# Cluster layer: values stored tile by tile, third convolution evicted sorted by offset, spread values half by half, fillers at the group norm

## The diff under test

Five edits, all in the cluster layer. The values are stored by tile, each as soon as it is evicted, and the load waits for all seven stores. ScalarE evicts xh so that the positions of one quarter with the same offset j lie together (seven runs of 112); a tile that holds the border of two quarters takes two activations, so ten in place of seven, and the products then read contiguous columns. The spread's products run over all j of half 0, then of half 1, and each half is evicted by ScalarE and VectorE in turns, where ScalarE had half 0 and VectorE half 1. Fillers are put ahead of the two group norm products (2 each), the first value product (1) and the first transpose (2).

```diff
@@ -95,7 +95,7 @@
 IMAGE_WAIT, NORM_WAIT = 2, 1
 BAND_WAIT, CENTRE_WAITS, MASK_WAIT = 5, (1, 1, 2, 2), 9
 SPREAD_WAIT, TURN_WAIT = 25, 14
-PRODUCT_WAIT = 1
+PRODUCT_WAIT, MOMENTS_WAIT, VALUE_WAIT = 1, 2, 2
 
 
 class Banks:
@@ -818,7 +818,7 @@
     keys += ["centre_rows"] + [("vt", g) for g in range(GH)]
     keys += ["score", "square", "feat_centre", "centre3", "centre_cols", "centre_norm", "dot"]
     keys += [("simt", 0), ("simt", 1), "count", "feat_sum"]
-    keys += [("spread", half, j) for j in range(J) for half in range(2)]
+    keys += [("spread", half, j) for half in range(2) for j in range(J)]
     for stage, c in NORM_BEHIND:
         keys += [("w2", c)] if stage == "last" else norm_keys(stage, c)
     return keys
@@ -879,8 +879,15 @@
             return bass.AP(dram.tensor, dram.offset, [(J * GC, NP), (N1 * GC, G), (1, J * GC)])
 
         def positions(tile, q, j):
-            a = tile[0:C, q * N1 + j:q * N1 + j + 1]
-            return bass.AP(a.tensor, a.offset, [a.ap[0], (J, NP)])
+            return tile[0:C, q * N1 + j * NP:q * N1 + (j + 1) * NP]
+
+        def by_offset(c):
+
+            cuts = [c * CH, *(q * N1 for q in range(1, 4) if c * CH < q * N1 < (c + 1) * CH), (c + 1) * CH]
+            for a, b in zip(cuts, cuts[1:]):
+                q, p = a // N1, a % N1 // J
+                yield (xh[0:C, q * N1:(q + 1) * N1].rearrange("c (j p) -> c j p", p=NP)[:, :, p:p + (b - a) // J],
+                       ps(("xh", c))[0:C, a - c * CH:b - c * CH].rearrange("c (p j) -> c j p", j=J))
 
         with nc.Block(no_gpsimd_drain=True) as block:
             @block.gpsimd
@@ -910,8 +917,8 @@
                 sp.dma_start(selections[:, :], consts["select"]).then_inc(select_loaded, 16)
                 for c in range(NCH):
                     moved(sp, ("val", c))
-                sp.dma_start(s.val_dram, val[0:C, :]).then_inc(val_stored, 16)
-                sp.wait_ge(val_stored, 16)
+                    sp.dma_start(s.val_dram[:, c * CH:(c + 1) * CH], val[0:C, c * CH:(c + 1) * CH]).then_inc(val_stored, 16)
+                sp.wait_ge(val_stored, 16 * NCH)
                 sp.dma_start(valn[:, :, :, :].rearrange("p g j c -> p g (j c)"),
                              by_position(s.val_dram)).then_inc(valn_loaded, 16)
                 for c in range(NCH):
@@ -936,12 +943,15 @@
 
             @block.tensor
             def _(pe):
-                group_norm_tensor(nc, s, pe, take, ps, filled)
-                group_norm_bias(nc, s, pe, take, ps, filled, weights)
+                group_norm_tensor(nc, s, pe, take, ps, filled, MOMENTS_WAIT)
+                group_norm_bias(nc, s, pe, take, ps, filled, weights, MOMENTS_WAIT)
+                take(pe, ("val", 0))
+                stay_warm(nc, s, ps(("val", 0)), 1)
 
                 def whole(m, w):
                     for c in range(NCH):
-                        take(pe, (m, c))
+                        if (m, c) != ("val", 0):
+                            take(pe, (m, c))
                         nc.tensor.matmul(ps((m, c))[0:C, 0:CH], w, s.x_rows[0:C + 1, c * CH:(c + 1) * CH],
                                          start=True, stop=True).then_inc(filled((m, c)), 1)
 
@@ -973,9 +983,12 @@
                                             start=(m == 0), stop=(m == M - 1))
                 last.then_inc(filled("centre_rows"), 1)
 
+                take(pe, ("vt", 0))
+                stay_warm(nc, s, ps(("vt", 0)), VALUE_WAIT)
                 pe.wait_ge(valn_loaded, 16)
                 for g2 in range(GH):
-                    take(pe, ("vt", g2))
+                    if g2:
+                        take(pe, ("vt", g2))
                     for i in range(4):
                         g, half = 2 * g2 + i // 2, i % 2
                         n = (4 - half) * GC
@@ -1077,8 +1090,8 @@
                 moved(pe, ("simt", 0))
                 moved(pe, ("simt", 1))
 
-                for j in range(J):
-                    for half in range(2):
+                for half in range(2):
+                    for j in range(J):
                         key = ("spread", half, j)
                         if half or j:
                             take(pe, key)
@@ -1115,7 +1128,10 @@
                                      ps("conv_centre")[0:GC, 0:G * M], ACT.Identity, bias=k["bc1"][:, :],
                                      scale=4.0 / N1).then_inc(emptied("conv_centre"), 1)
                 for c in range(NCH):
-                    copy(("xh", c), xh[0:C, c * CH:(c + 1) * CH], ps(("xh", c))[0:C, 0:CH])
+                    full(act, ("xh", c))
+                    for out, in_ in by_offset(c):
+                        last = nc.scalar.activation(out, in_, ACT.Copy)
+                    last.then_inc(emptied(("xh", c)), 1)
                 for g2 in range(0, GH, 2):
                     full(act, ("vt", g2))
                     src = ps(("vt", g2))[:, 0:4 * NP].rearrange("p (g h n) -> p g h n", g=2, h=2)
@@ -1142,7 +1158,7 @@
                     n = min(J, 4 * t + 4) - 4 * t
                     copy(("simt", t), simt[:, 4 * t:4 * t + n, :], ps(("simt", t))[0:G * M, 0:n * NP].rearrange(
                         "p (j n) -> p j n", n=NP))
-                for half, j in [(0, j) for j in range(J)]:
+                for half, j in [(half, j) for half in range(2) for j in range(half, J, 2)]:
                     key = ("spread", half, j)
                     copy(key, valn[:, GH * half:GH * (half + 1), j, :],
                          ps(key)[0:NP, 0:GH * GC].rearrange("p (g c) -> p g c", c=GC))
@@ -1273,7 +1289,7 @@
                 moved(dve, "feat_sum")
                 nc.vector.scalar_tensor_tensor(out=cen3m[:, :, :], in0=cen3m[:, :, :], scalar=counts[:, 1:2],
                                                in1=own, op0=ALU.mult, op1=ALU.mult).then_inc(out_ready, 1)
-                for half, j in [(1, j) for j in range(J)]:
+                for half, j in [(half, j) for half in range(2) for j in range(1 - half, J, 2)]:
                     key = ("spread", half, j)
                     full(dve, key)
                     nc.vector.tensor_copy(valn[:, GH * half:GH * (half + 1), j, :],
```

## What the kernel has to compute

```python
x = x + _L0_conv_ref(_gn(x), ...)
x = x + _L1_conv_ref(_gn(x), ...)        # the layer of the change
...
def _L1_conv_ref(x, Wv, bv, Wf, bf, W1, b1, Wc, bc, W2, b2, sim_alpha, sim_beta):
    value, feature, xh = conv1x1(x, Wv, bv), conv1x1(x, Wf, bf), conv1x1(x, W1, b1)
    # heads of 24 channels, then quarters: b*16 groups of c=24, N=784 positions
    value = value.reshape(b, N, c)       # a reshape: 24 neighbours in memory are one position
    centers = adaptive_pool(xh, CW, CH)  # M=4 centres of each group
    feature = fmap.reshape(b, N, c)
    centers = conv1x1(centers, Wc, bc).reshape(b, M, c)
    sim0 = softmax(centers @ swapaxes(value, -2, -1), axis=-2)
    centers = sim0 @ feature
    ...
    cn, xn = normalised centers, xh.reshape(b, c, N) swapped and normalised
    sim = sigmoid(sim_beta + sim_alpha * einsum('bmc,bnc->bmn', cn, xn))
    mask = one-hot of argmax(sim, axis=1); sim = sim * mask
    out = (einsum('bnc,bmn->bmc', feature, sim) + centers_feature) / (mask.sum(-1) + 1.0)
    out = einsum('bmc,bmn->bnc', out, sim)   # the spread
    return conv1x1(out, W2, b2)
```

## The kernel as it stood

| | value |
|---|---|
| median of 3 runs | 540.98 us |
| profiled execution, its own time | 540.17 us |
| span of its slowest core (core 7) | 538.4 us |
| spans of the 8 cores | 527.9 to 538.4 us |
| mean granted TensorE clock of the dies | 0.928, 0.924 |
| busy in the span: PE, VectorE, ScalarE, GpSimd | 464.8, 288.3, 159.1, 52.6 us |

### Profiler output for the unedited kernel

One profiled execution on the slowest core, in us unless ns is written; L12 is line 12 of the kernel. 1 busy time (PEld: TensorE's weight loads), 2 busy tenths in 40 slices (PEclk: granted clock), 3 DMA queues, 4 the chain that ended last, 5 costly groups with the idle time before them and its releaser, 6 DMA issues. The chain is left out here.

```text
span 538.4 us, 7415 instructions; the slowest of 8 cores (527.9 to 538.4 us)
## 1 busy us (share of the span) xinstructions
PE 464.8 (86%) x2813; PEld 357.9 (66%) x2813; DVE 288.3 (54%) x600; ACT 159.1 (30%) x320; POOL 52.6 (10%) x41
## 2 busy tenths in 40 slices
PE   2799989999999876597999997999799917889983
PEld 1398868767989544245968765866599915768651
DVE  3699899746955341642223219443133300898697
ACT  4510212210202120233410206134022300597395
POOL 6200440000000000051400000200000000021011
PEclk9999999999999988697575999799989966999998
DMA  8800001721264542126940150043766131000002
GB/s 226 286 2 1 0 1 43 191 58 55 61 173 121 145 118 76 51 89 196 293 196 0 51 129 2 14 174 153 195 135 146 42 92 41 1 2 1 1 14 78
DMA packets 33479, 49.19 MB, mean 91 GB/s; under 512 B 6164, under 2 KB 29124, under 8 KB 32516
## 3 DMA queue, kind: packets, MB, share of 16 engines
q1 hardware_dynamic: 28596, 45.92, 30.4%
q10 hardware_dynamic: 4848, 2.80, 1.8%
HBM read 30.39 MB, written 18.32 MB: 90 GB/s over the span
## 5 line engine op out<-in xcount | busy, mean ns | idle before, releaser
L512 PE MATMUL psum<-stream_high,wconv_high 128*98 128x392 f32 (+1 forms) x248 | 80.1, 323 | 0.8 <-DVE stream_low L736 0.8
L512 PE MATMUL psum<-stream_high,wconv_low 128*98 128x392 f32 (+1 forms) x248 | 79.3, 320 | 0.0
L512 PE MATMUL psum<-stream_low,wconv_high 128*98 128x392 f32 (+1 forms) x248 | 79.3, 320 | 0.0
L160 PE MATMUL psum<-small_consts 128*128 128x320 f32 x162 | 55.0, 493 | 24.5 <-PEq L2116 14.1
L160 PEld LDWEIGHTS psum<-small_consts 128*128 128x128 f32 x162 | 33.7, 216 | 39.5 <-issue 20.4
L553 PE MATMUL psum<-band,vt 112*32 112x336 f32 (+6 forms) x312 | 40.6, 642 | 7.5 <-DMA band<-image 7.5
L512 PEld LDWEIGHTS psum<-stream_high,wconv_high 128*98 128x98 f32 x248 | 40.8, 165 | 7.0 <-DVE stream_low L736 2.2
L512 PEld LDWEIGHTS psum<-stream_high,wconv_low 128*98 128x98 f32 x248 | 40.9, 165 | 3.9
L512 PEld LDWEIGHTS psum<-stream_low,wconv_high 128*98 128x98 f32 x248 | 40.9, 165 | 3.8
L553 PEld LDWEIGHTS psum<-band,vt 112*32 112x32 f32 x312 | 22.5, 132 | 24.5 <-issue 20.7
L1751 POOL CAST hq<-act 128x448 fp8e5<-128x448 f16 x14 | 10.1, 722 | 181.6 <-DVE act L1957 150.9
(11 more groups left out here) (265 smaller groups left out, 832.7 us busy)
## 6 DMA issues: line engine op xcount, KB each, us to landing
band<-image SPq DMA_DIRECT2D x30, 224.0 KB, 4.3
image<-prob SPq DMA_DIRECT2D x12, 392.0 KB, 4.3
turn<-rowf SPq DMA_DIRECT2D x6, 768.0 KB, 3.3
colin<-turn SPq DMA_DIRECT2D x12, 336.0 KB
m<-m_in SPq DMA_DIRECT2D x1, 3584.0 KB, 20.3
band<-image SPq DMA_DIRECT2D x12, 176.0 KB, 4.1
ma<-ma_in SPq DMA_DIRECT2D x1, 1856.0 KB, 24.7
band<-taps_in SPq DMA_DIRECT2D x1, 1372.0 KB, 13.6
```

What stands on the lines that cost most here:

```text
L160: nc.tensor.matmul(out[:, 0:WARM_COLS], s.k["ident"][:, :], s.small_consts[:, 0:WARM_COLS], start=True, stop=True)
L512: last = nc.tensor.matmul(ps(key)[0:2 * TAPS, 0:2 * pairs * QV], wconv[w][:, first:first + 2 * TAPS], rows if pairs == QC else rows[:, :, ...
```

## A guess before measuring

The prediction took one dependent chain in the cluster layer, alternating between TensorE, evictions and DRAM trips, to set the end. Gains of 2.4 + 0.6 + 0.6 + 3.4 + 0.5 = 7.5 us gave 533.5 us, range 529 to 538.5.

## Measured

Faster: a run takes 1.3% less time than it did.

The changed kernel took 535.15 us (median of 4 runs, 530.65 to 549.01), the kernel before 540.87. The ratio is 0.9865, with a 95% interval of 0.9828 to 0.9902: 1.35% faster, 7.3 us by the ratio (the ends of the interval give 5.3 and 9.3 us). One run, at 549.01, was disturbed on one die and counts only in the median and the spread of times, not in the ratio. The profiled execution took 530.65 us; its cores span 521.7 to 528.9 us (before 527.9 to 538.4).

A forecast was written before the change was run, and what follows sets the result against it.

The forecast's parts named there:

- the dot: Dot products of the cluster layer: 56 records at the scores' pace take 8.2 us in place of 11.6, 3.4 us gained.
- The case named as the way to lose: Cluster layer: the dot's pace set by clock, not stride, with slower xh evictions and fillers costing 2 us: about 543 us.
- slower strided evictions: ScalarE's evictions of xh: strided PSUM reads would double their time and delay the transposes' evictions; part of the 543 us case.
- the spread: Spread products: a half stored earlier brings nothing, as 50 filler records run gapless to the last convolution; 0 us.
- The group norm: Norm and value products: 2.2 us to gain on value records, fillers holding small products back up to 1.5; 0.6 us counted.
- The values: Store and load of the values by tile: they land near 245 us and transposes start near 247.3, 2.4 us gained.
- quicker transposes: Transposes after the values: with no idle stretch ahead the clock should be high in part of them, 0.6 us gained.
- The mask: 18 filler records behind the dot end about 1 us after the mask is ready; a better clock returns half, 0.5 us.

## Review

### Why the prediction of 533.5 us came close, and which of its steps failed

**The main cause of the gain is that TensorE reads contiguous columns of xh in the dot products.** With the sorted eviction alone the kernel before took 0.9922 of its time, and with it alone taken out of the changed kernel the gain shrank from 1.35% to 0.3%. The 56 matmul records of the dot went from 11.2 to 5.5 us between first and last start (median of the cores). With every seventh column as weights a record takes 200 ns (11.2 us / 56) and a weight load 297 ns in the trace; with contiguous ones 98 ns (5.5 / 56) and 178 ns at the high clock. The Trainium skill, page "SBUF — State Buffer", section "Door 1: The DMA port swizzle", says that a read pays for each access that crosses to another line of 16 bytes. Here neighbouring columns lay 28 bytes apart, and the trace agrees in direction, with 200 ns against 98 at the granted clock of 1.00; no run here tells the lines from the step itself.

**That gain needs the high clock.** Strided, a record took 200 ns at the granted clock of 1.00 and of 0.50. Contiguous, it took 98 ns at 1.00 and 187 ns at 0.50: on one core of the kernel with the sorted eviction alone the clock fell in the middle of the dot, and the dot took 7.5 us in place of 5.5. One core in each of three other kernels with the sorted eviction took 7.4 to 7.6. On the other seven cores of the kernel with the sorted eviction alone, and on all eight of the changed kernel, the dot ran at 1.00 from start to end. The squares of xh, 14 records that run at 0.50, gained as little from contiguous columns: 2.96 us before, 2.79 after on core 7.

**The prediction had the step and half mis-sized it.** It gave the dot 8.2 us, at the pace of the scores, which have contiguous weights of the same size at 147 ns a record, and so forecast a gain of 3.4 us. Measured were 5.7. The scores run at a mixed clock (0.66 of full speed on core 7) and the sorted dot at a full one, so 147 ns was a mean of records at 98 and at 187 ns and not the pace of contiguous weights at the high clock. The case named as the way to lose, that the clock and not the stride sets the dot's pace, did not come: with the strided reads put back, windows of two microseconds touched 12 records each at the granted clock of 1.00 and at 0.50. The slower strided evictions that it also named did not come either: ScalarE's activations of 448 elements took 0.54 us as before, and a tile in two pieces 0.60.

**The step that failed is the spread: "a half stored earlier brings nothing, 0 us".** It looked at the stores and at the fillers behind them, and took the products' own time for unchanged. It was not: 2.2 us between first and last start became 3.9. Before, half 0 read its operands from partitions 0 to 31 and half 1 from 32 to 63, in turns; now seven products in a row read the same 32. When the old order was put back alone, the spread took 2.2 us again and the kernel 0.9831 of the time before in place of 0.9865 (the intervals of the two overlap). When in that old order, of products, banks and evictions, the products of both halves were given the same partitions 0 to 31, it took 4.5 us: the order of banks and of evictions is not the cause, the shared partitions are. ScalarE and VectorE did not hold it up; in the changed kernel they waited for the products (waits of core 7: who waited for what, us in total, times, the longest):

```profile
ACT valn L1122 <- PE psum L1099: 6.0, 6, 4.5
DVE valn L1295 <- PE psum L1099: 2.4, 5, 1.2
```

The Trainium skill, page "TensorE: Matmul & The Clock Gate", section "The mechanism", says that a weight load overlaps with products in flight only when it goes to another group of rows of the array. The trace agrees: on core 7 the 28 records took 2.53 us in turns, 90 ns each, and 4.25 us with each half in a row, 152 ns.

**The slow spread cost as much again behind it.** On five of eight cores, the slowest among them, the fillers behind the spread took 15.5 us and not 13.8, as they come in a fixed number and the granted clock fell: on the slowest core to a mean of 0.58 in their first four microseconds. With the old spread no core had 15.5, in three kernels: at most 14.6, where TensorE waited 0.6 us for the load of the spread values. With the old order on shared partitions all eight had 15.5 or more. But with the slow spread in place and the sorted eviction put back all cores had 13.8 or 13.9, and with the slow spread and either group of new fillers left out one core of eight had 15.5 or more. So every fall that was seen came behind a slow spread, and a slow spread alone does not bring it; what else decides is open. The 1.7 us of the spread itself are on every core of the changed kernel; the 1.7 behind it are the median of one profiled execution, and need not return in the next.

**The group norm was forecast at 0.6 us and brought 1.9.** With the fillers ahead of the norm's two products and of the first value product left out (533.89 us) the stretches show both sides. They hold the norm's products back by 1.1 us (8.6 to 9.7), as the prediction said of fillers at the low clock (up to 1.5). But what the value products regain is 3.0 us (22.0 to 19.0), where it read 2.2 from core 7. The cores differ in when the clock rises: the first 14 value records took 7.3 to 8.8 us before, and 5.50 on every core now.

**The values were forecast at 2.4 us for an earlier start and 0.6 for quicker transposes; it was the other way round.** The sum was itself a little high: fillers of 1.1 us behind 246.4 end at 247.5 and not 247.3, which leaves 2.2. Core 7 waited 3.4 us for the values before, but it was the extreme; the others waited 0.5 to 2.2 (median of all, 1.5), and the two new fillers took 1.1 of that back. Without the fillers at the norm the transposes began 30.6 us after the last projection, and before the change 30.4. So the store by tile, paired with its fillers, brought no earlier start; with these fillers alone left out the transposes began 1.2 us sooner. What the store brought is the clock: with the idle stretch gone the transposes took 3.0 us in place of 5.1. No run has the store by tile alone, and none leaves out both groups of fillers, but neither group is needed alone: with either left out the transposes took 3.0 or 3.1 on every core, and in the two kernels without the store by tile 5.1 and 4.8. Two cores of the kernel before, which waited least for the values (0.5 and 0.7 us), had 3.1 already.

**The mask** was forecast at 0.5 us and gave 0.4, as its fillers now run at the high clock and end before the mask.

The measured ratio puts the kernel at 533.6 us, where 533.5 were forecast, and the layer lost 7.0 us where the sum had 7.5. That is luck, since errors cancel: the dot gave 2.3 us more, the spread cost 3.4 that were not counted. The rest of the program is level (218.2 and 217.4 us).

### What to carry to other kernels

Weights that TensorE reads with a step of seven float32 elements cost twice the time here at the high clock (200 against 98 ns a record) and 7% more at the low one (200 against 187). Sorting them in an eviction that has to run anyway cost nothing that the chain shows: a tile in two pieces took ScalarE 0.60 us in place of 0.54. Price such a step with rows at the same granted clock, and ask which clock the products will run at. When small products on different partition groups are put into another order, ask what overlapped before: grouping them by half can undo it. Before fixed numbers of fillers are added ahead of a wait, look on every core at whether the wait is still there, since the slowest core is not the typical one.

### What the runs showed of the hardware that was not expected

- Two products on partitions 0 to 31 and 32 to 63 overlap, each of 192 columns: 90 ns a record in turns, 152 ns in a row. With the same turns, but every product on partitions 0 to 31, core 1 needed 4.80 us for 28 records, 171 ns each.
- With every seventh column as weights a record takes the same 200 ns at the granted clock of 1.00 and of 0.50, with contiguous columns 98 and 187. The clock fell to 0.50 in the strided dot on all cores of both kernels that have it, with TensorE busy throughout; on three cores of one of them it had stood at 0.50 to 0.58 in the dot's first 1.4 us and risen to 1.00 before that.
- A fall of the clock lengthens a fixed number of fillers: the 50 records behind the spread took 15.41 us on core 0, where core 7 had 13.73.
- The sums behind the mask took 5.3 to 5.4 us on all cores before and after, but 7.0 to 8.6 on some cores in five of the six other kernels; on core 5 with the spread put back, the granted clock was 0.71 and then 0.50 there. What decides on which cores it falls was not found.
